# Ternary weights turned into two homes, one piece of side work per slot, and the residual added in the output stage

### Which function is being tuned?

```python
xn = layernorm(x)                                # x: (8, 2048, 2048) float32
# attention: 8 heads of 256, 2 key/value heads, rotary embedding
q, k = rope(xn @ Wq), rope(xn @ Wk); v = xn @ Wv
out = softmax(causal(q k^T / 16)) @ v
qp = einsum('bhtd,hd->bht', q[..., :3], dirs)    # one number per head and position
kp = einsum('bhsd,hd->bhs', k[..., :3], dirs)
geo_out = softmax(causal(qp[:, None] * kp[None, :])) @ v
out = out + scale_h * (geo_out - out)            # head_scales, one per head
attn = out @ Wo
# feed-forward with ternary weights
thr = 0.7 * mean(|w|, axis=-1)
ffn = xn @ ternary(w, thr).T + bias              # ternary: 1, 0 or -1
return x + attn + ffn
```

### Which lines change?

- The order of the jobs: F jobs of a head's first block of weights stand at `qt` 2 to 5 and of its second block at 12 to 15, Q jobs of the next head at 6 to 11 (in the last head these six slots have no job). Before, F and Q jobs alternated in pairs, and the last head had no job at `qt` 6 and 11 to 15.
- The ternary steps and ropes are dealt out over other slots; the row sums stand at `qt` 8 and 15 instead of 8 and 1 of the next head.
- `qf` has two homes, used in turn. The ternary steps write and read `tern` itself, without `ltn`.
- The load of `XT` into `xy` and its addition leave the attention stage. `xy` has four buffers; VectorE waits for the store of four F jobs before. In the output stage `XT` is loaded into eight buffers `xb` and added to `yb` on VectorE, four tiles ahead.
- The multiplication of reciprocal and head scale is merged into the two scalings that follow. The float32 mask `maskG` gives way to the bf16 `maskS`, and `cm` is bf16.
- `wq` is loaded one quarter per slot, with a semaphore for each quarter; the load of `kpb` moves from `qt` 2 to 10.
- The loads of `aoT` wait, each, for the last F job of its quarter of `xnT`.

```diff
@@ main_job
-    if h == H - 1:
-        k = qt - 2 if qt < 6 else qt - 3 if 7 <= qt < 11 else None
-    elif g == 0:
-        k = j - 2
-    elif j < 2:
-        k = 2 * g + j
-    else:
-        return ("Q", h + 1, g - 1, j - 2)
-    return None if k is None else ("F", 2 * h + k // 4, k % 4)
+    if qt < 6:
+        return ("F", 2 * h, qt - 2)
+    if qt >= 12:
+        return "F", 2 * h + 1, qt - 12
+    return ("Q", h + 1, (qt - 6) // 2, qt % 2) if h < H - 1 else None
@@ rope_at
-    if j == 0 and g >= 2 and h < H - 1:
-        return (h + 1, g - 2)
+    if qt in (8, 10) and h < H - 1:
+        return (h + 1, (qt - 8) // 2)
@@ tern_step -> tern_steps, tern_sum
-    if 1 <= qt <= 5:
-        return 2 * h + 1, qt - 2
-    if 8 <= qt <= 12 and h < H - 1:
-        return 2 * h + 2, qt - 9
+    odd = {0: [0], 1: [1, 2], 3: [3]}
+    even = {9: [0, 1], 11: [2, 3]}
+    if qt in odd:
+        return 2 * h + 1, odd[qt]
+    return (2 * h + 2, even[qt]) if qt in even and h < H - 1 else None
...
+    return {8: 2 * h + 2, 15: 2 * h + 3}.get(qt)
@@ tern_turn
-    return 2 * h + 1 if qt == 6 else 2 * h + 2 if qt == 14 and h < H - 1 else None
+    return 2 * h + 1 if qt == 5 else 2 * h + 2 if qt == 13 and h < H - 1 else None
@@ SyncE
-            def load_xT(k):
-                _, o, tb = F_LIST[k]
-                if k >= 3:
-                    sp.wait_ge(d_y[k % 3], 16 * (k // 3))
-                sp.dma_start(out=xy[k % 3][:],
...
-                if o >= 1:
-                    sp.wait_ge(p_job, JOB[("F", o - 1, 3)] + 1)
+                if o >= 2:
+                    sp.wait_ge(p_job, JOB[("F", o - 2, 3)] + 1)
...
-                key = main_job(s)
-                if key and key[0] == "F" and F_NO[key] + 1 < len(F_LIST):
-                    load_xT(F_NO[key] + 1)
-
-            sp.wait_ge(p_job, JOB[F_LIST[-1]] + 1)
             for h in range(H):
+                sp.wait_ge(p_job, JOB[("F", NT - 1, h // 2)] + 1)
...
+                if n >= NXB:
+                    sp.wait_ge(v_r, n - NXB + 1)
+                sp.dma_start(out=xb[n % NXB][:],
+                             in_=ap["XT"][o * 128:(o + 1) * 128, tb * 512:(tb + 1) * 512]
+                             ).then_inc(d_xb[n % NXB], 16)
@@ VectorE, f_copy
-                ve.wait_ge(d_x[k % 3], 16 * (k // 3 + 1))
                 ve.wait_ge(p_job, n + 1)
-                ve.scalar_tensor_tensor(xy[k % 3][:], jbank(BANK[n]), bias[:, o:o + 1], xy[k % 3][:],
-                                        ALU.add, ALU.add).then_inc(v_job, 1)
+                if k >= 4:
+                    ve.wait_ge(d_y[k % 4], 16 * (k // 4))
...
+                ve.tensor_scalar(xy[k % 4][:], jbank(BANK[n]), bias[:, o:o + 1], None, ALU.add).then_inc(v_job, 1)
@@ VectorE, join
-                    ve.tensor_tensor(sm[:, 6:8], sm[:, 4:6], hs2[:, 2 * h:2 * h + 2], ALU.mult
-                                     ).then_inc(v_sm, 1)
...
-                    ve.tensor_scalar(g_[:, 0:kl], g_[:, 0:kl], sm[:, 7:8], None, ALU.mult).then_inc(v_sc, 1)
-                    ve.tensor_scalar(e[:, 0:kl], e[:, 0:kl], sm[:, 6:7], None, ALU.mult).then_inc(v_sc, 1)
+                    ve.tensor_scalar(g_[:, 0:kl], g_[:, 0:kl], sm[:, 5:6], hs2[:, 2 * h + 1:2 * h + 2],
+                                     ALU.mult, ALU.mult).then_inc(v_sc, 1)
+                    ve.tensor_scalar(e[:, 0:kl], e[:, 0:kl], sm[:, 4:5], hs2[:, 2 * h:2 * h + 1],
+                                     ALU.mult, ALU.mult).then_inc(v_sc, 1)
@@ VectorE, output stage
+            def residual(n):
+                ve.wait_ge(d_yb[n % NYB], 16 * (n // NYB + 1))
+                ve.wait_ge(d_xb[n % NXB], 16 * (n // NXB + 1))
+                ve.tensor_tensor(yb[n % NYB][:], yb[n % NYB][:], xb[n % NXB][:], ALU.add).then_inc(v_r, 1)
+            for n in range(4):
+                residual(n)
             for n in range(64):
-                ve.wait_ge(d_yb[n % NYB], 16 * (n // NYB + 1))
+                ve.wait_ge(v_r, n + 1)
...
+                if n + 4 < 64:
+                    residual(n + 4)
```

More of the change, by code:

```diff
@@ L45, in host_constants @@
     d["maskS"] = m.astype(bfd)
-    d["maskG"] = m.astype(np.float32)
     return d
@@ L138, in end_job, with tern_steps @@
     return ("QP",) + pair if pair else None
-def tern_step(s):
+def tern_steps(s):
     if s >= NU:
@@ L145, in tern_step, with tern_sum @@
     h, qt, _, _ = unit(s)
-    if 1 <= qt <= 5:
-        return 2 * h + 1, qt - 2
-    if 8 <= qt <= 12 and h < H - 1:
-        return 2 * h + 2, qt - 9
-    return None
+    odd = {0: [0], 1: [1, 2], 3: [3]}
[3 more added lines that the diff above has]
+    return (2 * h + 2, even[qt]) if qt in even and h < H - 1 else None
+def tern_sum(s):
+    if s >= NU or unit(s)[0] == H - 1:
+        return None
+    h, qt, _, _ = unit(s)
+    return {8: 2 * h + 2, 15: 2 * h + 3}.get(qt)
 def tern_load(s):
@@ L254, in build_program @@
     inp("maskS", [128, 128], BF16)
-    inp("maskG", [128, 128], F32)
     ap["OUTT"] = nc.dram_tensor("OUTT", [C, T], F32, kind="ExternalOutput").ap()
@@ L296, in build_program @@
         qT = new("qT", 2 * T, BF16)
-        qf = new("qf", C, BF16)
+        qf = [new(f"qf{k}", C, BF16) for k in range(2)]
         cs = [new(f"cs{k}", 1024, BF16) for k in range(2)]
@@ L304, in build_program @@
         ptb = new("ptb", 12 * 512, BF16)
-        xy = [new(f"xy{k}", 512, F32) for k in range(3)]
+        xy = [new(f"xy{k}", 512, F32) for k in range(4)]
         ao = [new(f"ao{k}", 512, BF16) for k in range(2)]
@@ L308, in build_program @@
         tern = new("tern", C, BF16)
-        ltn = new("ltn", 1024, BF16)
         ident = new("ident_sb", 128, BF16)
@@ L312, in build_program @@
         maskS = new("maskS_sb", 128, BF16)
-        maskG = new("maskG_sb", 128, F32)
         hs = new("hs_sb", H, F32)
@@ L323, in build_program @@
         tqb = new("tqb", 4, F32)
-        cm = new("cm", 2 * NT * H, F32)
+        cm = new("cm", 2 * NT * H, BF16)
         sums = [new(f"sums{k}", 8, F32) for k in range(2)]
@@ L343, in build_program @@
         yb = [over(f"yb{k}", 512, F32, "es0", 2048 * k) for k in range(NYB)]
+        NXB = 8
+        xb = [over(f"xb{k}", 512, F32, "qT" if k < 4 else "kpb0", 2048 * (k % 4)) for k in range(NXB)]
         def kcol(kv, half, lo):
@@ L364, in build_program @@
         d_wk = sem("d_wk")
-        d_wq = sem("d_wq")
+        d_wq = [sem(f"d_wq{k}") for k in range(4)]
         d_wf = sem("d_wf")
@@ L369, in build_program @@
         d_kpb = [sem(f"d_kpb{k}") for k in range(2)]
-        d_qf = sem("d_qf")
-        d_x = [sem(f"d_x{k}") for k in range(3)]
-        d_y = [sem(f"d_y{k}") for k in range(3)]
+        d_qf = [sem(f"d_qf{k}") for k in range(2)]
+        d_xb = [sem(f"d_xb{k}") for k in range(8)]
+        d_y = [sem(f"d_y{k}") for k in range(4)]
         d_pt = [sem(f"d_pt{k}") for k in range(4)]
@@ L402, in build_program @@
         v_pc = sem("v_pc")
+        v_r = sem("v_r")
         v_o = sem("v_o")
@@ L416, in _ @@
         def _(sp):
-            for dst, src in ((ident, "ident"), (dirs, "dirs"), (maskS, "maskS"), (maskG, "maskG"),
+            for dst, src in ((ident, "ident"), (dirs, "dirs"), (maskS, "maskS"),
                              (hs, "HS"), (bias, "BIAS")):
@@ L432, in _ @@
                     load_cs((3, 4, 12, 15).index(tt))
-            def load_xT(k):
-                _, o, tb = F_LIST[k]
-                if k >= 3:
-                    sp.wait_ge(d_y[k % 3], 16 * (k // 3))
-                sp.dma_start(out=xy[k % 3][:],
-                             in_=ap["XT"][o * 128:(o + 1) * 128, tb * 512:(tb + 1) * 512]
-                             ).then_inc(d_x[k % 3], 16)
             def turn_tern(o):
                 sp.wait_ge(v_q, 5 * o + 5)
-                if o >= 1:
-                    sp.wait_ge(p_job, JOB[("F", o - 1, 3)] + 1)
[L446 to L451, removed]
+                if o >= 2:
+                    sp.wait_ge(p_job, JOB[("F", o - 2, 3)] + 1)
+                sp.dma_start(out=qf[o % 2][:].rearrange("p (c n) -> p c n", n=128), in_=tern[:],
+                             transpose=True).then_inc(d_qf[o % 2], 16)
             turn_tern(0)
@@ L484, in _ @@
                     next_cs += 1
-                if qt == 2 and h < H - 1:
+                if qt == 10 and h < H - 1:
                     if h >= 1:
@@ L501, in _ @@
                              in_=ao_dram[2 * h:2 * h + 2].rearrange("c p t -> p c t")).then_inc(d_aoT[h], 16)
-            for k in range(3):
-                sp.wait_ge(d_y[k], 16 * len([f for f in range(len(F_LIST)) if f % 3 == k]))
+            for k in range(4):
+                sp.wait_ge(d_y[k], 16 * len([f for f in range(len(F_LIST)) if f % 4 == k]))
             for k in range(4):
                 sp.wait_ge(d_pt[k], 16 * (NU // 4))
+            sp.wait_ge(a_eg, NU)
+            sp.wait_ge(p_s, NU)
             for n in range(64):
@@ L531, in load_wq @@
                              in_=ap["WQ"][q * 512:(q + 1) * 512, h * 256:(h + 1) * 256]
```

(72 more changed lines are left out.)

### What does the profiler show before the change?

One profiled execution on the slowest core, in us unless ns is written; L12 is line 12 of the kernel. 1 busy time (PEld: TensorE's weight loads), 2 busy tenths in 40 slices (PEclk: granted clock), 3 DMA queues, 4 the chain that ended last, 5 costly groups with the idle time before them and its releaser, 6 DMA issues.

```text
span 1229.3 us, 18526 instructions; the slowest of 8 cores (1209.7 to 1229.3 us)
## 1 busy us (share of the span) xinstructions
PE 1086.9 (88%) x5416; PEld 508.6 (41%) x5416; DVE 755.1 (61%) x1685; ACT 525.1 (43%) x982; POOL 165.4 (13%) x285
## 2 busy tenths in 40 slices
PE   0799998798998998998989999998958589999997
PEld 0345544344444444444444444443423234444443
DVE  3556646697788788778778788678756602111211
ACT  2344423475475565566566566556544500000000
POOL 3000000101211211201211111110021003111211
PEclk9999998899999999999989999999988689999999
DMA  9955113957968957967987987994897397984452
GB/s 187 245 139 184 48 41 89 163 146 165 187 144 167 187 128 166 182 151 157 182 174 154 195 192 148 165 187 99 162 154 133 65 327 188 233 262 137 146 169 79
DMA packets 254371, 197.50 MB, mean 161 GB/s; under 512 B 185016, under 2 KB 213816, under 8 KB 252224
## 3 DMA queue, kind: packets, MB, share of 16 engines
q1 hardware_dynamic: 206752, 116.57, 44.4%
q0 software_dynamic: 47520, 79.74, 29.1%
HBM read 131.22 MB, written 41.98 MB: 141 GB/s over the span
## 4 chain that ended last, share of the span: by engine, by line
PE 72%; DMA 9%; DVE 7%; issue 6%; ACT 2%; SPq 1%; POOL 0%; another core or an unknown queue 0%; DVEq 0%; ACTq 0%; POOLq 0%
PE ps_t L641 14%; PE ps_j L641 13%; PE ps_s L764 9%; PE ps_t L741 6%; PE ps_s L723 5%; PE ps_j L764 4%; PE ps_t L764 4%; PE ps_s L724 4%; PE ps_s L641 4%; PE ps_s L627 3%; DVE nmx L966 3%; PE ps_j L741 3%; DMA wv<-WV 3%; DMA pt<-es 3%; DMA wf<-WF 1%
## 5 line engine op out<-in xcount | busy, mean ns | idle before, releaser
L1082 ACT ACTIVATE es<-ps_s,nmx 128x128 bf16<-128x128 f32 (+15 forms) x128 | 149.2, 1165 | 207.3 <-DVE nmx L966 196.5
L966 DVE TENSOR_REDUCE nmx<-ps_s 128x1 f32<-128x128 f32 (+15 forms) x128 | 164.9, 1288 | 72.7 <-PE ps_s L726 72.6
L1070 ACT ACTIVATE eg<-kpb,nmg,qp 128x128 bf16<-128x128 bf16 (+14 forms) x120 | 148.7, 1239 | 77.5 <-DVE es L982 77.5
L723 PE MATMUL ps_s<-kT,qT 128*128 128x512 bf16 (+2 forms) x320 | 120.2, 376 | 53.7 <-ACT es L1082 51.7
L641 PE MATMUL ps_t<-xnT,qf 128*128 128x512 bf16 x512 | 118.5, 385 | 11.5 <-DMA qf<-tern 11.5
L724 PE MATMUL ps_s<-kT,qT 128*128 128x512 bf16 (+2 forms) x320 | 117.8, 380 | 0.0
L641 PE MATMUL ps_j<-xnT,qf 128*128 128x512 bf16 x512 | 115.7, 379 | 0.0
L641 PE MATMUL ps_j<-xnT,wq 128*128 128x512 bf16 x480 | 111.0, 385 | 0.0
L641 PE MATMUL ps_t<-xnT,wq 128*128 128x512 bf16 x480 | 110.2, 383 | 0.0
L982 DVE TENSOR_TENSOR es<-es,eg 128x128 bf16<-128x128 bf16 (+15 forms) x128 | 92.8, 725 | 13.7 <-DVE es L980 0.5
L993 DVE TENSOR_TENSOR yb<-ps_s,yb 128x512 f32<-128x512 f32 x32 | 19.9, 683 | 119.5 <-PE ps_s L764 119.5
(11 more groups left out here) (161 smaller groups left out, 1625.9 us busy)
## 6 DMA issues: line engine op xcount, KB each, us to landing
xt<-X SPq DMA_DIRECT2D x16, 1024.0 KB, 9.4
wf<-WF POOLq DMA_DIRECT2D x32, 512.0 KB, 7.0
xy<-XT SPq DMA_DIRECT2D x64, 256.0 KB, 5.2
y_dram<-xy POOLq DMA_DIRECT2D x64, 256.0 KB, 4.9
yb<-y_dram SPq DMA_DIRECT2D x64, 256.0 KB, 5.7
OUTT<-yb POOLq DMA_DIRECT2D x64, 256.0 KB, 3.6
cs<-CS SPq DMA_DIRECT2D x36, 256.0 KB, 4.7
wq<-WQ POOLq DMA_DIRECT2D x32, 256.0 KB, 8.8
```

The source lines that it names most:

```text
L723: pe.matmul(o, q0, kT[:, k0:k0 + w], start=True, stop=False)
L966: ve.reduce_max(nmx[s % 2][:], ps_s[:, b0:b0 + (s % NT + 1) * 128], AX.X, negate=True).then_inc(v_mx, 1)
L1070: ac.activation(e[:, 0:kl - 128], kpb[h % 2][:, 0:kl - 128], AF.Exp, bias=nmg[:, s:s + 1], scale=qp[:, s:s + 1], accum_out=sm[:, 2:3])
L1082: ac.activation(es[s % 3][:, 0:kl], ps_s[:, b0:b0 + kl], AF.Exp, bias=nmx[s % 2][:], accum_out=sm[:, 0:1]).then_inc(a_es, 1)
```

### How fast was the old version?

| | before |
|---|---|
| median time of three runs | 1229.6 us |
| time of the profiled execution | 1230.8 us |
| its span on the profiled core (all cores: 1209.7 to 1229.3) | 1229.3 us |
| TensorE matmul busy | 1086.9 us, 88% |
| VectorE busy | 755.1 us, 61% |
| ScalarE busy | 525.1 us, 43% |
| chain that ended last: TensorE, DMA, VectorE, issue | 72%, 9%, 7%, 6% |
| TensorE busy from 410 to 510 us (attention, 100 us) | 94.42 us |
| TensorE busy from 910 to 1012 us (end of attention, 102 us) | 68.24 us |

### What was expected?

The prediction took TensorE to bound most of the kernel, with gains only where the chain leaves it. Its terms, 14 + 5 + 8 + 4 - 3 = 28 us off, gave 1202 us, 1182 to 1226 in 8 of 10 cases.

### Did it help?

Slower: a run takes 1.4% more time than it did.

The changed kernel takes 1245.2 us (median of four runs, 1238.7 to 1251.5) against 1229.1 us for the kernel before (median of four). The ratio is 1.0139, with a 95% interval of 1.009 to 1.0187: slower, by more than the noise. The profiled execution took 1239.8 us; its slowest core is core 3, with a span of 1238.3 us.

What follows compares the result with a forecast made beforehand.

Steps and rivals of the forecast that it cites:

- The step that failed: Output stage: 64 additions and 16.8 MB of loads fit beside VectorE's and DMA's work; 3 us added, mainly waiting for first tiles.
- The wait for the turned ternary block: Last head: F jobs moved to tiles 12 to 15 no longer wait 15.4 us for the turned block; 14 us off.
- The refilled slots at the end of the last head: Last head: moved F jobs fill slots where TensorE worked 29.7 of 48 us; empty slots go to tiles 6 to 11; 5 us off.
- SyncE freed of the `XT` loads in the attention stage: Early attention stage: without the XT load waiting for a store of y, the chain's hold goes; 8 us off.
- The middle heads: Middle heads: one 153 ns VectorE operation per slot goes, mostly hidden, and DMA traffic is lighter; 4 us off.
- The way to the other side that the prediction named: Seven heads: ScalarE's second row sum stalls about 6 us each for wf, 42 us, ending about 1244 us; slower by over 1% 0.09.

### Why was the prediction wrong?

1202 us with a gain of 28 us was forecast; the kernel became 1.4% slower. The main cause: the change moves the loads of `XT` (the residual, 16.8 MB) and their additions into the output stage, and there these loads meet DMA engines that are already full in the stage's first half. The stage grew from 231.6 to 251.9 us, and in the kernel before, with nothing but this move, to 250.7 us. With the residual put back into the attention stage it was 231.6 us again. The other four terms of the forecast, 31 us together, came to 13.3 us, so the forecast was too high on that side as well; but with the loss of 3 us that it allowed the kernel would still have gained some 10 us.

**The step that failed:** the prediction took VectorE's 33 busy us of 184 and a mean DMA share of 0.60 in the output stage, concluded that 64 additions and 16.8 MB of loads fit there, and added 3 us. The term measured 20.3 us. The half on VectorE's busy time held: with all 64 additions but only eight of 64 loads TensorE ran without a gap after the stage's first pause. The half on DMA was wrong, because 0.60 was an average over two halves. The kernel before, cut finer on the core that was read:

```profile
core 1: us, PE busy (x) PEld busy (x) DVE busy (x) ACT busy (x) POOL busy (x), PEclk, DMA share, GB/s
...
1030.00:1050.00 20.00, 20.00 (x94) 9.06 (x93) 2.48 (x4) 0.00 (x0) 6.42 (x11) 1.00 1.08 209
1050.00:1075.00 25.00, 25.00 (x118) 11.37 (x116) 5.06 (x8) 0.00 (x0) 5.83 (x10) 1.00 1.07 240
1075.00:1100.00 25.00, 25.00 (x118) 11.32 (x116) 5.06 (x8) 0.00 (x0) 4.33 (x8) 1.00 0.87 274
1100.00:1130.00 30.00, 30.00 (x141) 13.62 (x140) 4.96 (x8) 0.00 (x0) 4.30 (x8) 1.00 0.53 158
1130.00:1160.00 30.00, 30.00 (x141) 13.58 (x140) 4.96 (x8) 0.00 (x0) 4.33 (x8) 1.00 0.52 163
```

Until 1100 us the engines had little or no room (shares 1.08, 1.07, 0.87), as the last two parts of the output weights are loaded then; after it they were half idle (0.53, 0.52). TensorE lost nothing by that, so no wait pointed to it. With the change, the loads of y and `XT` and the stores take a share of 0.80 where no weights are loaded (1130 to 1160 us). The weights had added about 0.5 to the share in the kernel before, so both together want about 1.3 (an estimate from these shares), more than there is. On the slowest core of the kernel after, TensorE's gaps lie between 1010 and 1100 us, and none after 1130 us. Three runs bear this out. With only the first eight tiles loaded the stage took 239.1 us. With all tiles loaded but VectorE waiting for none of them it took 250.7 us, so the bytes cost as much without the wait for `XT`. With the weight loads spread over twice as many tiles it took 242.1 us, and the kernel was level with the one before (ratio 1.0012, 0.9966 to 1.0057).

One part of this is argued and not tested. VectorE adds the residual four tiles ahead, in one order with the projection's additions, so that a late load holds up additions whose own tiles are ready. In the kernel after, 23 to 28 of a core's first 32 projection additions came directly behind a residual's addition that had waited for its load, 11 to 12 us (median) after their own residual had been added. From 1075 to 1100 us TensorE still had a gap of 3.8 us on the slowest core although the DMA share was 0.81. How much of the 20.3 us this order adds to the full engines stays open, because every run with the loads in the output stage keeps it.

"Perfetto Trace Analysis" in the Trainium skill, section "Identifying the Most-Contended Engine", advises HBM utilization over occupancy of the DMA engines, and then to find which DMA resource binds. "HBM Reference" in the Trainium skill, section "Specifications (TRN2)", gives about 358 GB/s for a core when both cores of a pair stream; by the first step alone the 209 to 240 GB/s of this stretch would leave room. The measurement decides: it was the DMA share near 1 that showed where more bytes cost time.

**The wait for the turned ternary block, 14 us forecast.** The mechanism was right, the size half of it: the wait went, and the slot (one query tile of one head) in the last head that held it shrank from 12.6 to 6.0 us (medians over cores, between the starts of successive row maxima). The 15.4 us, of the block's transposing transfer, came from the chain of core 1, where TensorE waited 11.5 us; on the other cores it waited 5.3 to 8.7 us. The reading was taken on the slowest core, where this wait was at its longest.

**The refilled slots at the end of the last head, 5 us forecast:** the four slots from tile 11 on went from 29.1 to 25.4 us, 3.7 us, as forecast in kind. The last head as a whole went from 93.4 to 84.4 us.

**SyncE freed of the `XT` loads in the attention stage, 8 us forecast:** about right, but for the first head only, which went from 94.8 to 89.5 us; its first row maximum came 2.3 us earlier. In the kernel before with nothing but the residual moved the first head also took 89.5 us, so this gain belongs to the move. The move has this gain and the large loss in one.

**The middle heads, 4 us forecast:** nothing. Heads one to six take 572.3 us before and 571.4 us after (sums of medians). VectorE gains no time: the merged multiplication comes back as 15 us in the two scalings, and its busy time from 200 to 960 us is 602.8 us before and 601.7 us after on core 0. The new places of rope and ternary steps move time from slot to slot: the one after tile 12 went from 8.7 to 5.8 us, the one after tile 9 from 6.9 to 8.4 us. The change also adds waits for late quarters of the query weights `wq`, which the prediction did not see (5 to 11 us of TensorE per core). With these quarters loaded earlier the waits went and the last head started at 852.4 instead of 860.3 us (medians over cores), but the last head took longer, and the output stage started no earlier (967.9 against 968.8 us). The move of the residual alone is a better measure of what the rest did: with it the last head started at 853.5 us (865.0 us before), so up to there the other parts of the change cost some 7 us, and in the last head they gained some 4 (from its start to the output stage 113.2 us with the move alone, 108.8 us with the whole change).

**The way to the other side that the prediction named,** ScalarE stalled at the second row sum by its load of weights, `wf`, gave 1244 us. That this is close to the measured time is chance; it was not what happened: ScalarE waits for `wf` seven times and 21.5 us in all before, seven times and 23.7 us after, on the slowest cores. The chain does pass through these loads for longer, about 42 us against 18 between 190 and 985 us, but so it does with the residual moved alone and the row sums in their old places (36 us).

What else stays open: a test without the loads at tiles eight and later still leaves 7.5 us in the stage's first pause. It was not isolated whether the first `XT` loads there are held up by the loads of the attention result (`aoT`) or by those of y. Nor was it isolated which wait of SyncE makes the new order of the attention stage 51.8 us longer when the `XT` loads stay in it.

### What carries over to other kernels?

Before bytes are moved into a stage, cut that stage into stretches of 20 us and read the DMA share of each: a mean of 0.6 was here 1.00 from 1030 to 1100 us and about 0.5 after it, and no wait tells of it as long as the compute engine is ahead. Loads that are added to a stage go where its share is low, or the loads already there (weights needed only later) are spread first; here that halved the loss. Take the size of a wait from the median core as well as from the slowest: here TensorE waited 11.5 us for the turned block on the slowest core and 5.3 to 8.7 us on the others.

### What did the runs show of the hardware?

- The 16 DMA engines were full (shares of 1.00 to 1.10 in the stretches shown) at 209 to 268 GB/s when loads, stores and the output weights' float32-to-bf16 loads were mixed, on eight cores at once; the trace counts such a weight load at the 512 KB that land, not the 1 MB that is read. From 990 to 1010 us, mostly loads of `aoT`, the kernel before moved 371 GB/s at a share of 1.01. Here the rate at which the engines were full went with the mix.
- Stores took longer beside loads that another engine issues: from 1000 to 1240 us a 256 KB store to `OUTT` took 3.6 us to land before and 7.8 us after (medians on the profiled cores), with the `XT` loads issued by SyncE and the stores by GpSimd. "DMA: Bandwidth & Descriptors" in the Trainium skill, section "Issuing engines are not separate DMA queues", says that transfers of all issuing engines run on the same 16 DMA engines; the trace agrees.
- Bound by TensorE, the output stage took the same time on every core (231.5 to 231.6 us); with transfers holding TensorE up, in the kernel before with only the residual moved, it took 245.5 to 265.6 us across the eight cores. The slowest core decides, so the spread costs on top of the median.
- A second per-partition scalar made a bf16 scaling on VectorE 57 to 60 ns longer (507 and 503 to 564 and 563 ns), so that merging the small multiplication of 153 ns into two of them saved about 36 ns per slot (153 - 57 - 60).
